# Residual inputs written to PSUM as transposes, one half's pooled sums on VectorE, and other orders of work

## What was changed

In `L0_skip` and `L1_skip` the blocks of x and of a0 are written into PSUM first, as transposes, and the biases and branch products are added on top; before, the bias came first and the blocks were added by matmuls. The pooled sums of the first half are made by one VectorE sum over the tokens of the feature-major output; before, by four matmul groups. All engines get other orders of their calls, and there are a few more fills. The core of it:

```diff
 def L0_skip(t):
                 for c in range(Q):
+                    mm(B1[:, c * P:(c + 1) * P], xF[:, (t * Q + c) * P:(t * Q + c + 1) * P],
+                       ident[:], start=(c == 0), stop=False, is_transpose=True,
+                       skip_group_check=True)
+                for c in range(Q):
                     mm(B1[:, c * P:(c + 1) * P], chosen[:, (t * Q + c) * P:(t * Q + c + 1) * P],
-                       bias_r[0:9, :], start=(c == 0), stop=False, skip_group_check=True)
-                for c in range(Q):
-                    mm(B1[:, c * P:(c + 1) * P], xF[:, (t * Q + c) * P:(t * Q + c + 1) * P],
-                       ident[:], start=False, stop=False, skip_group_check=True)
+                       bias_r[0:9, :], start=False, stop=False, skip_group_check=True)
...
 def L1_skip(t, *free):
-                bias(G, UP_B)
+                pe.wait_ge(ld["ident"], 16)
                 pe.wait_ge(s["aF_ready"], t + 1)
                 for c in range(Q):
                     mm(G[:, c * P:(c + 1) * P], aF[t][:, c * P:(c + 1) * P], ident[:],
-                       start=False, stop=False, skip_group_check=True)
+                       start=(c == 0), stop=False, is_transpose=True, skip_group_check=True)
+                bias(G, UP_B, 0, Q, False)
...
 def evac_pool(t):
-                dve.wait_ge(s["pool_pre"], t + 1)
-                v.tensor_copy(pool_s[t][:], G[:, 0:HB]).then_inc(s["pooled"], 1)
+                if t == 0:
+                    dve.wait_ge(s["oF_ready"], 1)
+                    v.tensor_reduce(pool_s[t][:], view(oF[t], 0, [(S, HB), (1, S)]), AX.X, ALU.add)\
+                        .then_inc(s["pooled"], 1)
+                else:
+                    dve.wait_ge(s["pool_pre"], 1)
+                    v.tensor_copy(pool_s[t][:], G[:, 0:HB]).then_inc(s["pooled"], 1)
...
 TensorE, the front
             L0_skip(0)
+            pick_experts()
             L0_third(0, 0, 2)
-            pick_experts()
+            L0_first(1, 0, ("h_ready", 1))
             L0_third(0, 2, 4)
             L0_third_sr(0)
-            L0_first(1, 0, ("h_ready", 1))
...
 TensorE, the end
+            to_F("o", 0, 0, ("fF_ready", 2))
             ff_in(1, 2, ("g_ready", 4))
             ff_in(1, 3, ("g_ready", 5))
+            to_F("o", 0, 1)
+            ff_out(1, 0, 1)
+            ff_out(1, 1, 1)
             ff_out(1, 0, 0)
             ff_out(1, 1, 0)
-            pool_sum(0, 0)
-            pool_sum(0, 1)
-            pool_sum(0, 2)
-            pool_sum(0, 3)
...
 ScalarE
             apply(2, 0, 0)
             apply(2, 0, 1)
+            evac_h(0)
             keep_part(0, 0)
-            evac_h(0)
-            keep_part(0, 1)
             evac_q(0)
...
+            evac_o(0, 0, 2)
             ff_gelu(1, 3)
...
 VectorE
             gs_start()
-            setup_ids()
             gs_den(0)
...
             gs_row(1)
-            evac_biases()
+            setup_ids()
             gs_den(1)
```

More of the change, by code:

```diff
@@ L576, in pool_sum @@
                 after(free)
-                pe.wait_ge(s["o_ready"], Q if t == 0 else Q + c + 1)
+                pe.wait_ge(s["o_ready"], Q + c + 1)
                 at = c * Q
@@ L584, in gate_hidden @@
                 pe.wait_ge(s["pooled"], t + 1)
+                pe.wait_ge(s["o_ready"], Q)
                 at = HB
@@ L639, in _ @@
             L1_skip(0, ("gs_w", 2))
+            causal(0, 2, ("h_ready", 7))
+            fill(G)
             L1_up(0)
-            causal(0, 2, ("h_ready", 7))
+            to_F("a", 1, 0, ("aF_ready", 1))
+            to_F("a", 1, 1)
             fill(S_[2])
             fill(S_[2])
-            to_F("a", 1, 0, ("aF_ready", 1))
-            to_F("a", 1, 1)
             fill(S_[2])
@@ L653, in _ @@
             fill(G)
+            fill(G)
             L1_up(1)
-            fill(S_[2])
             to_F("h", 0, 0, ("aF_ready", 2))
@@ L658, in _ @@
             queries(0, ("z_ready", 2))
+            values(0, ("a1_tmp", 8))
+            fill(S_[2])
             keys(0)
-            values(0, ("a1_tmp", 8))
-            causal(0, 1, ("hid2_ready", 2))
+            fill(S_[2])
             causal(0, 0, ("hid_ready", 2))
             causal(0, 3, ("h_ready", 8))
+            causal(0, 1, ("hid2_ready", 2))
             scores(0, 0)
@@ L668, in _ @@
             to_F("h", 1, 0, ("hF_ready", 1))
+            to_F("h", 1, 1)
             subtract(0, 0)
-            to_F("h", 1, 1)
             subtract(0, 1)
+            queries(1, ("q_ready", 1))
             subtract(0, 2)
-            queries(1, ("q_ready", 1))
+            subtract(0, 3)
+            keys(1, ("k_ready", 1))
             values(1, ("v_ready", 1))
-            keys(1, ("k_ready", 1))
             causal(1, 2, ("ex_ready", 3))
-            subtract(0, 3)
             causal(1, 0, ("ex_ready", 1))
+            fill(S_[2])
             fill(S_[2])
@@ L682, in _ @@
             context(0, 2)
+            causal(1, 3, ("ex_ready", 4))
+            x1_skip(0, 0, ("v_ready", 2))
             context(0, 3)
-            causal(1, 3, ("ex_ready", 4))
+            fill(G)
+            fill(G)
+            fill(G)
             causal(1, 1, ("ex_ready", 2))
             scores(1, 0)
-            x1_skip(0, 0, ("v_ready", 2))
             to_F("c", 0, 0, ("hF_ready", 2))
@@ L697, in _ @@
             subtract(1, 0)
+            to_F("f", 0, 0, ("cF_ready", 1))
+            to_F("f", 0, 1)
+            ff_bias(0, 0)
             subtract(1, 1)
+            keep_warm(S_[0], 1, ("ex_ready", 5))
             subtract(1, 2)
-            keep_warm(S_[0], 1, ("ex_ready", 5))
-            keep_warm(S_[0], 1, ("ex_ready", 5))
             subtract(1, 3)
@@ L718, in _ @@
             wo(1, 0)
+            x1_skip(1, 1, ("ex_ready", 8))
             wo(1, 1)
@@ L760, in _ @@
             pool_sum(1, 2)
-            pool_sum(1, 3)
             gs_matrix(3)
             to_F("o", 1, 0, ("oF_ready", 1))
-            gate_hidden(1)
-            response_bias(1, 1, ("g_ready", 8))
+            to_F("o", 1, 1, ("g_ready", 7))
+            pool_sum(1, 3)
             response_bias(0, 0, ("gs_mc", 4))
@@ L768, in _ @@
             response(0, 0)
+            gate_hidden(1)
             response(0, 1)
-            to_F("o", 1, 1, ("g_ready", 7))
             gate_out(1)
+            response_bias(1, 1, ("g_ready", 8))
             response(1, 0)
@@ L939, in _ @@
             L0_gelu(1, 1)
+            L0_gelu(1, 2)
+            L0_gelu(1, 3)
             apply(0, 0, 0)
             apply(0, 0, 1)
-            L0_gelu(1, 2)
-            L0_gelu(1, 3)
-            first_gelu()
+            L0_second_gelu(1)
             evac_a(0)
             hid_gelu(0)
-            L0_second_gelu(1)
             apply(0, 1, 0)
             apply(0, 1, 1)
+            modulation()
             evac_a(1)
@@ L966, in _ @@
             exps(0, 2)
+            exps(0, 3)
             evac_q(1)
+            evac_v(1)
             split_q(1, 2)
+            keep_part(0, 1)
+            keep_part(1, 0)
             split_q(1, 3)
-            exps(0, 3)
-            evac_v(1)
             evac_c(0)
             apply(3, 0, 0)
+            keep_part(1, 1)
+            apply(3, 0, 1)
             exps(1, 0)
@@ L982, in _ @@
             evac_c(1)
-            keep_part(1, 0)
-            keep_part(1, 1)
+            first_gelu()
             ff_gelu(0, 2)
@@ L1082, in value_ones @@
                     .then_inc(s["vones_ready"], 1)
-            split_biases()
             set_up()
             gs_root(0)
+            split_biases()
+            gs_root(1)
             zero_vbd(0, 0)
             zero_vbd(0, 1)
+            gs_root(2)
+            gs_root(3)
+            gate_bias()
+            gs_root(4)
+            gs_root(5)
             zero_vbd(0, 2)
             zero_vbd(0, 3)
[L1091 to L1097, removed]
             gs_root(6)
+            gs_root(7)
             minus_mean(0, 0, 0)
+            minus_mean(0, 0, 1)
             rstd_of(0, 0, 0)
-            gs_root(7)
-            minus_mean(0, 0, 1)
             rstd_of(0, 0, 1)
             gs_root(8)
+            zero_vbd(1, 0)
             gs_root(9)
@@ L1123, in _ @@
             gs_root(13)
+            zero_vbd(1, 1)
+            zero_vbd(1, 2)
             rstd_of(1, 1, 0)
             rstd_of(1, 1, 1)
+            zero_vbd(1, 3)
+            gs_root(14)
+            value_ones(0)
             value_ones(1)
-            gs_root(14)
-            gs_root(15)
             minus_mean(2, 1, 0)
             rstd_of(2, 1, 0)
+            gs_root(15)
+            gs_root(16)
             minus_mean(2, 1, 1)
             rstd_of(2, 1, 1)
-            gs_root(16)
             gs_root(17)
@@ L1138, in _ @@
             gs_root(21)
+            gs_root(22)
             minus_mean(3, 0, 0)
@@ L1413, in _ @@
             gs_sym(2)
+            evac_biases()
             gs_res(2)
@@ L1440, in _ @@
             gs_row(7)
+            stats(0, 0, 0)
             stats(0, 0, 1)
```

(75 more changed lines are left out.)

38 lines of the change are left out of this document (9 added, 29 removed).

## What the kernel has to compute

```python
# L0: one of three branches per sequence, residual, LayerNorm
out = jnp.where(c == 0, out_nr, jnp.where(c == 1, out_tsr, jnp.where(c == 2, out_sr, jnp.zeros_like(x))))
y = x + out
...
# L1: adapter with one of 16 experts per sequence, residual, LayerNorm
hidden = jnp.einsum('bsa,da->bsd', hidden, up_W) + up_b
x = hidden + residual
...
# L2: pre-LayerNorm attention (16 heads) and feed-forward, then a gate
x1 = x + attn_out
x2 = x1 + ff
return x + g * (x2 - x)
...
# L3: a gate from the pooled tokens, and a basis from two Gram-Schmidt runs
U_o = gram_schmidt(U)
V_o = gram_schmidt(V)
basis = U_o @ V_o.T
pooled = hidden_states.mean(axis=1)
h1 = jax.nn.relu(pooled @ gate_w1.T + gate_b1)
base_act = jax.nn.sigmoid(h1 @ gate_w2.T + gate_b2)
...
feats = (hidden_states @ basis) @ basis.T[:, :R]
response = feats @ resp_w.T + resp_b + safety_bias
return hidden_states + strength * response
```

## Where the time went without the edit

| what | value |
|---|---|
| time, median of 2 runs | 111.52 us (108.98 to 114.07) |
| the profiled execution, its time | 110.15 us |
| the profiled execution, its span | 108.4 us |
| TensorE matmul busy | 99.0 us (91%) |
| VectorE, ScalarE, GpSimd busy | 80.9, 54.3, 40.3 us |
| mean granted TensorE clock | 0.937 |
| chain of waits | TensorE 79%, VectorE 8%, issue 3%, DMA 2%, GpSimd 2%, ScalarE 2% |

### One profiled run, no edit

One profiled execution on the slowest core, in us unless ns is written; L12 is line 12 of the kernel. 1 busy time (PEld: TensorE's weight loads), 2 busy tenths in 40 slices (PEclk: granted clock), 3 DMA queues, 4 the chain that ended last, 5 costly groups with the idle time before them and its releaser, 6 DMA issues.

```text
span 108.4 us, 3301 instructions
## 1 busy us (share of the span) xinstructions
PE 99.0 (91%) x1211; PEld 63.3 (58%) x1211; DVE 80.9 (75%) x419; ACT 54.3 (50%) x114; POOL 40.3 (37%) x96
## 2 busy tenths in 40 slices
PE   5999999999999994799898999979999999999980
PEld 1333599336893561449634386925757784877870
DVE  4497656785689998779899996979887748635562
ACT  0058207988405427378679662058576765503110
POOL 0692134283248967505611203450113741110000
PEclk9999999999999999579958999965699999999999
DMA  2682940000000000000000000000000000000005
GB/s 78 202 274 41 300 164 9 0 0 0 0 0 0 3 0 6 6 0 6 0 6 0 6 6 0 9 0 0 6 0 6 0 0 0 0 3 0 0 6 194
DMA packets 2503, 3.61 MB, mean 33 GB/s; under 512 B 322, under 2 KB 1559, under 8 KB 2487
## 3 DMA queue, kind: packets, MB, share of 16 engines
q1 hardware_dynamic: 2144, 3.20, 9.3%
q10 hardware_dynamic: 343, 0.20, 0.6%
HBM read 2.87 MB, written 0.52 MB: 31 GB/s over the span
## 4 chain that ended last, share of the span: by engine, by line
PE 79%; DVE 8%; issue 3%; DMA 2%; POOL 2%; ACT 2%; DVEq 0%; POOLq 0%
PE S L351 8%; PE S L508 7%; PE S L561 7%; PE B L420 4%; PE B L469 4%; PE B L371 4%; PE S L516 4%; PE B L529 4%; PE G L567 3%; PE G L486 2%; PE B L477 2%; DMA col<-in_col 2%; PE B L386 2%; PE B L395 2%; PE B L567 2%
## 5 line engine op out<-in xcount | busy, mean ns | idle before, releaser
L1007 POOL TENSOR_TENSOR gss<-gsw,half_pos 64x1 f32<-64x1 f32 x31 | 16.9, 544 | 42.8 <-DVE gsw L1176 42.6
L1022 POOL TENSOR_TENSOR rstd<-ve,half_neg 128x2 f32<-128x2 f32 x16 | 11.3, 706 | 3.4 <-DVE ve L1264 1.0
L1183 DVE TENSOR_TENSOR gsu<-gss,col 64x1 f32<-64x1 f32 x31 | 4.6, 147 | 9.6 <-POOL gss L1007 9.3
L1195 DVE TENSOR_SCALAR gsc<-gsw,gsr 64x2 f32<-64x2 f32 x31 | 8.7, 279 | 0.9
L351 PE MATMUL S<-xF,w 128*128 128x512 f32 x16 | 8.7, 674 | 0.0
L508 PE MATMUL S<-htsr,qb 32*128 32x32 f32 x256 | 7.8, 272 | 0.0
L508 PEld LDWEIGHTS S<-htsr,qb 32*128 32x128 f32 x256 | 7.5, 186 | 0.3
L561 PE MATMUL S<-hF,w 128*128 128x512 f32 x16 | 7.6, 605 | 0.0
L907 ACT ACTIVATE ex<-S,col 128x512 f32<-128x512 f32 x8 | 5.5, 687 | 3.7 <-PE S L561 3.6
L1207 DVE SCALAR_TENSOR_TENSOR gsw<-gsw,gsc 64x1 f32<-64x1 f32 (+30 forms) x31 | 7.1, 229 | 0.0
L420 PE MATMUL B<-ident,n 128*128 128x128 f32 x24 | 5.3, 320 | 1.8 <-ACT n L835 1.6
(11 more groups left out here) (189 smaller groups left out, 231.3 us busy)
## 6 DMA issues: line engine op xcount, KB each, us to landing
w<-in_w SPq DMA_DIRECT2D x1, 512.0 KB, 4.8
w<-in_w0b SPq DMA_DIRECT2D x1, 320.0 KB, 2.9
w<-in_w SPq DMA_DIRECT2D x1, 288.0 KB, 2.9
xF<-in_xFa SPq DMA_DIRECT2D x1, 256.0 KB, 3.1
xF<-in_xFb SPq DMA_DIRECT2D x1, 256.0 KB, 4.3
w<-in_w SPq DMA_DIRECT2D x1, 256.0 KB, 3.8
out_dram<-res SPq DMA_DIRECT2D x1, 256.0 KB, 2.1
out_dram<-res SPq DMA_DIRECT2D x2, 128.0 KB, 1.7
```

The lines of the kernel that those rows point to most:

```text
L1007: nc.gpsimd.tensor_tensor(gss[:, i:i + 1], gsb[i % 2][:, 0:1], half_pos[:], ALU.pow)\
L1022: nc.gpsimd.tensor_tensor(rstd[:, two], ve[:, two], half_neg[:, 0:2], ALU.pow)\
L1195: v.tensor_scalar(view(gsc, i, [(R, 2)], rows=2 * R), view(gsw, i, [(2 * R + (i % 2) * (R + 1) - i, 2)], rows=2 * R), gsr[:, one], gsr[:, ...
```

## Timing with the edit

The kernel now needs 2.6% more time.

The changed kernel is slower: 113.15 us median of 11 runs (112.00 to 114.64) against 111.24 us median of 10 runs (108.98 to 114.36) of the kernel before. The ratio is 1.026, with a 95% interval from 1.017 to 1.035.

The account below looks back on a forecast made before the run. TensorE was taken to bound the kernel where the change acts; 1.3 + 0.58 + 0.4 + 0.8, about 3.1 us, was to bring 111.52 to 108.4 us, range 105.6 to 111.2.

Parts of the forecast that it names:

- the other orders give about 0.8 us by shorter waits: Around the LayerNorms: the remaining changes of call order were taken to shorten waits, for about 0.8 us more.
- work taken off TensorE counts wherever it stands on the chain: Where the change acts: TensorE, busy for 99.0 of 108.4 us with 79% of the chain, was taken as the bound.
- Transposes in place of matmuls against the identity, 2 x 0.65 = 1.3 us: x blocks, twice on the chain: four fp32 matmuls against the identity cost 1.09 us, four plain transposes 0.44 us.
- The a0 blocks, counted 0: These blocks stand where the chain runs through VectorE, GpSimd and ScalarE, so nothing was counted for them.
- The first stored residual part (kept) moved behind the eviction that follows it, up to 0.58 us: In the chain's stretch through VectorE, GpSimd and ScalarE: the move was to take up to 0.58 us out.
- The first half's pooled sums taken off TensorE, half of 0.79 us: Near the Gram-Schmidt finish: 0.4 us counted, since a VectorE sum over 128x512 must come before the same finish.
- The Gram-Schmidt steps start earlier with the id set-up behind step 0: Front, VectorE: moving the set-up, 3.00 us in one operation, was to suffice against row 11, out only at 30.50 us.
- The way to the other side that the prediction named, a clock that falls, to 114 us: LayerNorm stretches: with less real work TensorE waits and its granted clock stays down two more 2.7 us slices; slower chance 0.07.

## Review

### Why the prediction was wrong

The prediction was 108.4 us (105.6 to 111.2) and faster; the measured time is 113.15 us, against 111.24 us before. The main cause is the new order of the calls in the attention stretch, from the first queries to the first feed-forward matmul. With the old order put back there the changed kernel took 111.18 instead of 112.73 us, while the kernel before took 110.94 us on the same chip: by these medians 1.55 of 1.79 us. (Both had 16 small matmuls put into the front, which keep small a stall of TensorE that depends on the build.) The times of the two overlap (110.31 to 111.94 and 111.11 to 114.30 us), so that rests on the spans of their instructions at a like clock: 107.8 us in both runs at 0.933 against 109.2 and 109.6 us at 0.937 and 0.938, and 109.1 to 109.4 us in three runs at 0.918 against 110.8 to 112.4 us at 0.920 to 0.924. That the new order costs time is thus shown; how much of the loss it is, less exactly, since up to 0.47 us of the pair's difference can be stalls that hang on the place in the program.

**The step that failed: that the other orders give about 0.8 us by shorter waits, and with it that work taken off TensorE counts wherever it stands on the chain.** No row stood behind the 0.8 us, and the other orders made more waits. TensorE's busy time did fall, from 99.0 to 97.0 us in the profiled executions (the changed kernel with the 16 matmuls had 99.0 us at a lower clock), but in the stretch from the first queries to the first feed-forward matmul its waits rose from 1.85 to 4.42 us and the stretch grew from 34.14 to 36.02 us. With TensorE 91% busy it looked as if only its work mattered; but it is so busy only as long as each call stands where its operands are ready. Of the 2.57 us more, 1.62 us stand ahead of the first scores, where the kernel before had no wait, and 0.95 us behind the first scores of the second half; in between it waits 1.00 us in both kernels.

From the first queries to the first scores the kernel takes 6.11 us at full clock, where it took 5.21 us at a mean clock of 0.68 before: the chain of waits runs from 41.40 to 50.06 us through VectorE (statistics, centring, the split of the queries, with Gram-Schmidt steps in between), and the value projection now stands ahead of the keys and waits 0.60 us for VectorE. Another 0.54 us is a stall without a releaser. From there to the scores of the second half it takes 17.67 instead of 14.62 us, and all of these 3.05 us are busy time of TensorE: the residual skip of the first half (0.91 us in the chain) and three fills (0.75 us) were put ahead of those scores, and the clock, which stood at half from about 53 to 60 us and before only from 54 to 58 us, makes up about 1.6 us (an estimate: the lengths times 1 less the clock, 17.67 x 0.19 less 14.62 x 0.12). The part that follows is 2.07 us shorter, but at a clock of 1.00 instead of 0.76. Undoing the start alone, keys ahead of values and the old order on VectorE and GpSimd up to the first scores, moved the first scores 0.91 us forward and left those of the second half where they were (67.67 and 67.73 us), with 112.75 us in all. So the start put back alone does not mend it; which single call of the rest is the cause was not taken apart.

**Transposes in place of matmuls against the identity, 2 x 0.65 = 1.3 us.** The size was right: 0.44 and 0.45 us instead of 1.09. In two profiles of the new front in which the clock held, those of the kernel with the old attention order put back, the first queries came at 42.50 and 42.58 us instead of 43.90, so a gain of 1.3 to 1.4 us reached the end of the front, transposes and new orders together. In the profile of the changed kernel they came at 43.95 us: the clock stood at its half level from about 15 to 19 us and ate the gain. Put into the kernel before alone, the transposes even lost (113.12 us against 110.71), with a stall of 1.83 us at another place; with that away they were level (111.0 us against 111.21), four of five runs at a clock of 0.922, and at a like clock faster in the one run that allows it (a span of 107.1 us at 0.952 against 108.5 to 109.5 us).

**The a0 blocks, counted 0.** No run separates them from the x blocks. With all transposes and no new order, at full clock, the first half's sum was done 0.64 us earlier, the second half's 0.21 us, and the first queries came 0.35 us earlier: about a quarter of the 1.3 us. The rest of the 1.32 to 1.40 us that the new front brought at full clock thus hangs on its other orders, taken together with the transposes; these helped, and those of the attention stretch hurt.

**The first stored residual part (kept) moved behind the eviction that follows it, up to 0.58 us.** It gained nothing. ScalarE's timeline, first of the kernel before:

```profile
42.29 0.68 ACT L897 ACTIVATE kept<-a1T,left 128x128 f32<-128x128 f32 x2
42.97 0.78 ACT L843 ACTIVATE hF<-B,col 128x512 f32<-128x512 f32 x1
```

And of the kernel after:

```profile
43.03 0.78 ACT L848 ACTIVATE hF<-B,col 128x512 f32<-128x512 f32 x1 [0.59 <-PE B L421]
```

The eviction starts at 43.03 instead of 42.97 us. Before, the kept part ran while TensorE was making the transposes that the eviction needs; now ScalarE is idle for 0.59 us in that time, and the kept part runs behind it, at 43.71 us. A piece of the chain is worth only what lies between it and the next releaser, and that was nothing here.

**The first half's pooled sums taken off TensorE, half of 0.79 us counted because a VectorE sum comes into the Gram-Schmidt finish.** From the first feed-forward matmul to the end of the last VectorE operation it takes 27.96 instead of 28.18 us, 0.22 us less, with all that changed there; what the sums alone gave was not separated. The reason for halving did not hold: the sum of 0.68 us runs while VectorE waits for GpSimd anyway, and the two Gram-Schmidt operations around it lie 0.73 us apart (96.63 and 97.36 us), before without it 0.71 us (95.00 and 95.71 us).

**The Gram-Schmidt steps start earlier with the id set-up behind step 0.** They did, but that this suffices did not hold. Row 2 came at 9.49 instead of 11.51 us and row 7 at 20.14 instead of 22.23 us. Then the lead of 2 us was lost: both statistics of the first half now stand behind row 7 and waited 0.52 us for TensorE's sum, and the next step waited for its power on GpSimd, which now makes both means and roots of these statistics first (1.29 us, up to 25.15 us). Row 11 was out at 30.34 instead of 30.50 us, and at 29.69 us where the same front ran at full clock.

**The way to the other side that the prediction named, a clock that falls, to 114 us.** The time was near it, but the cause is another. In the profiled executions the mean clock was 0.953 after and 0.937 before, and the attention stretch had 0.91 after and 0.80 before, and was longer all the same. At nearly the same clock in that stretch (0.80 and 0.82), old and new attention orders took 34.90 and 37.42 us. What the clock did do is to hide the gain of the front: one and the same front on TensorE ran at half clock for about 3.5 us between 15 and 20 us in four profiles (first queries at 43.80 to 43.95 us) and at full clock in two (42.50 and 42.58 us), and TensorE was busy without a break in that time. The transposes may have a part in it, since six of the nine profiled kernels that have them lost the clock between 11 and 21 us, and neither of the two without; with one profile of each that is not shown. The Trainium skill, in "TensorE: Matmul & The Clock Gate", section "What's actually happening", calls the gate's watch over TensorE "free-running" and says that "it doesn't reset when your kernel starts"; the traces agree in that the level at a fixed place of the program differs from one profile to another, with the 43.95 and 42.58 us of one front. TensorE's timeline of the same two matmuls, the changed kernel:

```profile
16.93 1.91 PE L351 MATMUL S<-xF,w 128*128 128x512 f32 x2
```

And the changed kernel with the old attention orders and 16 small matmuls in the front, in which this part has the same order:

```profile
16.32 1.02 PE L351 MATMUL S<-xF,w 128*128 128x512 f32 x2
```

1.91 and 1.02 us for the same work is the whole difference between the two levels of the clock. A gain of 1.3 us in the front can thus be there in one execution and gone in another.

### What to carry to other kernels

An engine that is 91% busy is not a bound to which only its work counts: cut the span at two or three fixed points and compare length, busy time and clock of each piece, since 2.0 us less busy time and 3.7 us more waiting (span less busy time: 9.4 and 13.1 us) make a slower kernel. A change of the order of calls has no gain of its own until the wait that it shortens is named in the rows, together with what ends next to it: moving 0.58 us off the chain brought nothing, because the next releaser was already there. Take a change of work and a change of order apart before they are judged, compare builds in which stalls without a releaser are equally small, and where times overlap, compare spans at a like clock.

### What the runs showed of the hardware that was not expected

**Stalls without a releaser, at the same places of every program.** In bursts of 128 matmuls with a new weight load each, TensorE stood still for 1.83 us after 107 matmuls in the kernel before with the transposes alone and, after 106, in the changed kernel with the old attention orders. In the kernel before it was 0.47 us, in the changed one 0.57 and 0.54 us. Counted from the start of the program, all 14 stalls of 0.25 us or more, in nine of the eleven profiled kernels, stand after 329 to 332, 580 to 582 or 704 to 706 matmuls, and each ends 1.24 to 1.56 us after a 16 KB transfer on an instruction queue of the DMA. That makes it likely that TensorE waits for its next instructions; no run tested it. Sixteen small matmuls in the front moved other work to these places: in the first of the two kernels the stall was gone (0.16 us ahead of the burst is left), in the second 0.46 us at another place was the largest.

**A VectorE operation held up while GpSimd writes zeros.** The timelines of the changed kernel, VectorE and GpSimd:

```profile
42.14 0.95 DVE L1269 TENSOR_SCALAR ve<-mv 128x2 f32<-128x2 f32 x1
...
41.97 1.09 POOL L1049 MEMSET vbd<- 128x576 f32 x2
```

The same operation takes 0.17 us everywhere else but once; here it ends at 43.09 us, just behind the two memsets (43.06 us), and it stands on the chain ahead of the first scores. The three other profiled kernels with GpSimd's memsets at the new place show it, too (0.95 or 0.96 us); none of the seven with the memsets at the old place do. The Trainium skill, in "SBUF — State Buffer", section "Who interferes with whom", describes an exclusive lock on a port pair that VectorE and GpSimd share, in which, when a VectorE operation uses both ports, the loser waits for the whole instruction; the trace agrees in that the operation was held up, with 0.95 instead of 0.17 us, though to the end of the second memset and not of the first. It did not decide the time: the changed kernel with the old attention orders and the 16 small matmuls has it as well and took 111.18 us.
